# Scaling and summing the read-out heads: from GpSimd and VectorE to ScalarE, with the norms folded into one epsilon

## The chip, the cores and the metric

The kernel runs on one core of a Trainium2 chip (trn2). The metric is device time in microseconds (us) of one execution. Three runs of the kernel before took 1538.91 to 1539.33 us, with a median of 1539.05.

The engines are named as the profile names them: PE (TensorE's matmuls; PEld its weight loads), DVE (VectorE), ACT (ScalarE), POOL (GpSimd) and SP (SyncE, which issues DMAs here).

## The reference, cut to what matters

There are 16 sequences of 256 tokens with 128 features. An attention layer with a recurrent state (8 heads, keys of 64, values of 128) is followed by a layer norm, a routed feed-forward part (8 experts) and another layer norm. What the change touches is how the state is read and normed:

```python
q = q / (jnp.linalg.norm(q, axis=-1, keepdims=True) + EPS)
k = k / (jnp.linalg.norm(k, axis=-1, keepdims=True) + EPS)
...
out = jnp.einsum('bhdv,bhd->bhv', s, qt)
...
y = y * jax.lax.rsqrt(jnp.mean(y * y, axis=-1, keepdims=True) + EPS) * w_hn
y = y.reshape(B, T, H * DV)
gate = jax.nn.sigmoid(jax.nn.silu(x @ w_u1 + b_u1) @ w_u2 + b_u2)
y = x + y @ w_out * gate
```

The kernel reads the state with the raw query, so y has to be divided by the query's norm (nrm) before the mean square is taken, or the norm has to be folded in: with r the raw read, y = r / nrm, and y * rsqrt(mean(y^2) + EPS) is r * rsqrt(mean(r^2) + EPS * nrm^2).

## The kernel before, in words

The 256 tokens of each sequence are cut into 8 chunks of 32 tokens (512 rows a chunk). All engines run one written-out program, chunk by chunk, each in its own fixed order; semaphores tie them together. While chunk c is in its state loop, the next chunk's decays and first keys are prepared; the head of the layer (gate, feed-forward, routing) for the chunk before runs in the triangular solve of chunk c.

Three stages of a chunk matter.

- **The front** works on four pairs of heads. For each pair p, ScalarE's `keys` (L873) copies k and q from PSUM to SBUF, `factors` (L920) takes eight exponentials of differences that GpSimd has made (`differences`, L727), and `squares` (L887) squares k and q for the norms. VectorE's `leaf_products`, `cross_products` and `end_products` (L1596 to L1640) multiply keys and factors; PE multiplies the results (`leaves`, `crosses`), turns the ends and sums the squares. The k and q banks are shared, so PE can make pair p+1's keys only after ScalarE has squared pair p's. In the same stretch ScalarE takes the rsqrt for the next chunk's input (`rsqrt_x`, L824), behind the exponentials of the fourth pair, and VectorE's `convolve` (L1493) needs it. The last two groups of reads of the chunk before are turned and projected here too.
- **The solve** (L1710) is VectorE's triangular elimination, together with the next chunk's membrane recurrence.
- **The state loop** has 8 tiles i (4 groups g of 128 rows, two halves q = i % 2 of four heads each). On PE (L1418 to L1457) a tile is: the product w; pieces of the next chunk's decays; `predict` of tile i+1 and `read_state` of tile i; at tiles 3 and 5 the first `turn` of group 0 or 1; at tiles 4 and 6 a `project`; the first half of `delta` of tile i-1; `read_chunk` of tile i, which completes the read in bank y; the second half of the delta; at tiles 3 and 5 the second `turn`. The delta of tiles 2g and 2g+1 waits until w of tile 2g+1 is copied out. On ScalarE (L1026 to L1061) a tile is: copy w; at tiles 3 and 5 copy the first turned half; drain the read y into `ysb` (L1050); copy the second turned half; square the drained tile of 512 columns into `ysq` (L1057); at even tiles `read_rstd` (L911: Ln and Exp on 8 columns) of the group before; the next chunk's decays, at tile 4 among them the long Ln of 2048 columns (L869). At tile 7 the next chunk's first keys come ahead of w, and the next chunk's first factors between w and the read.

How a group's reads are normed before: VectorE's `sum_squares` (L1762) reduces the four squared heads of each tile to `yss`, one tile late; `sum_read` (L1668) multiplies the eight sums by q2 = 1 / (128 nrm^2); ScalarE makes yr = exp(-0.5 ln(yss + EPS)); GpSimd's `scale_read` (L745) multiplies yr by 1 / nrm (L750) and then the whole group in `ysb` (128 x 1024) by yr (L753). PE's `turn` (L1321) of either half waits for that one signal, `yn_ready`. GpSimd's order in a chunk is: load x; scale the last group of the chunk before; differences of pairs 2 and 3; clear tu; xsum; scale groups 0 and 1; differences of the next chunk's pair 0; scale group 2; differences of its pair 1; keep h; scatter.

Of the kernel before, what the change touches and what calls it, by code (L numbers as in the profile page):

```python
# [26 lines left out]
P = 128  # L27
# [416 lines left out]
def attention(nc, a, hd, slot_d, zeroed, ctx, sb, sem):  # L444
# [56 lines left out]
    cvec, q2 = sb("cvec", [P, UN]), sb("q2", [P, UN])  # L501
# [78 lines left out]
    ysum_step, yn_ready = sig("ysum_step", TILES), sig("yn_ready", NG)  # L580
    yr_ready, ysq_ready = sig("yr_ready", NG), sig("ysq_ready", TILES)
# [109 lines left out]
    def _(pool):  # L691
# [53 lines left out]
        def scale_read(c, g, now):  # L745

            pool.wait_ge(yrs_ready.sem, yrs_ready.at(c, g + 1))
            settle(now)
            by2 = yr[:, :].rearrange("p (h a) -> p h a", h=2)
            pool.tensor_tensor(by2, by2, inv[:, 1, :].rearrange("p (a g h) -> p g h a", g=NG, h=2)[:, g, :, :],  # L750
                               ALU.mult).then_inc(yr_ready.sem, 1)
            pool.wait_ge(yr_ready.sem, yr_ready.at(c, g + 1))
            pool.tensor_tensor(ysb[:, g % 2, :, :], ysb[:, g % 2, :, :],  # L753
                               yr[:, :].unsqueeze(2).broadcast_to([P, H, DV]), ALU.mult).then_inc(yn_ready.sem, 1)

# [8 lines left out]
        def body(c, nxt, last):  # L764
            if nxt:
                load_x(nxt)
            if last:
                scale_read(last, NG - 1, c)
# [15 lines left out]
            scale_read(c, 0, c)  # L784
            scale_read(c, 1, c)
            if nxt:
                early_differences(nxt, 0, c)
            scale_read(c, 2, c)
            if nxt:
                early_differences(nxt, 1, c)  # L790
                pool.wait_ge(d_ready.sem, d_ready.at(nxt, 2))
                keep_h(nxt, c)
# [19 lines left out]
        iterations(pool, first, body, lambda c: scale_read(c, NG - 1, c))  # L812

    @block.scalar
    def _(act):
# [95 lines left out]
        def read_rstd(c, g):  # L911

            act.wait_ge(yss_ready.sem, yss_ready.at(c, g + 1))
            if g or later(c):
                act.wait_ge(yn_ready.sem, yn_ready.at(c, g) if g else yn_ready.at(c, NG, 1))
            act.activation(yr[:, :], yss[:, :], ACT.Ln, bias=eps_t[:, 0:1]).then_inc(ylog.sem, 1)
            act.wait_ge(ylog.sem, ylog.at(c, g + 1))
            act.activation(yr[:, :], yr[:, :], ACT.Exp, scale=-0.5).then_inc(yrs_ready.sem, 1)  # L918

# [38 lines left out]
        def body(c, nxt, last):  # L958
            keys(c, 1)
            if last:  # L960
                read_rstd(last, NG - 1)
# [3 lines left out]
            squares(c, 1)  # L965
            for p in range(2, HP):
                factors(c, p)
                ends_turned(c, p - 2)
                if nxt:
                    (square_x, rsqrt_x)[p - 2](nxt)  # L970
                if last:
                    turned(last, NG - 4 + p, 3 - p)
                keys(c, p)
                squares(c, p)
                if last and p == 2:
                    projected(last, NG - 2)
# [49 lines left out]
            for i in range(TILES):  # L1026
# [18 lines left out]
                if i in PROJECTIONS:  # L1045
# [5 lines left out]
                               ACT.Copy).then_inc(by.drained.sem, 1)  # L1051
                if i in TURNS:
                    turned(c, TURNS[i], 1)
                act.wait_ge(by.drained.sem, by.emptied(c, f"y{i}"))
                if i:
                    act.wait_ge(ysum_step.sem, ysum_step.at(c, i))
                act.activation(ysq[:, :, :], ytile, ACT.Square).then_inc(ysq_ready.sem, 1)  # L1057
                if i % 2 == 0 and i:
                    read_rstd(c, i // 2 - 1)
# [5 lines left out]
        def finish(c):  # L1065
            for q in range(2):
                turned(c, NG - 2, q)
            projected(c, NG - 2)
            read_rstd(c, NG - 1)
            for q in range(2):  # L1070
                turned(c, NG - 1, q)
            projected(c, NG - 1)
# [26 lines left out]
    def _(pe):  # L1099
# [221 lines left out]
        def turn(c, g, q):  # L1321

            pe.wait_ge(yn_ready.sem, yn_ready.at(c, g + 1))
# [163 lines left out]
    def _(dve):  # L1487
# [180 lines left out]
        def sum_read(c, g):  # L1668

            dve.wait_ge(ysum_step.sem, ysum_step.at(c, 2 * g + 2))  # L1670
            dve.tensor_tensor(by2(yss), by2(yss), of_group(q2[:, :], g), ALU.mult).then_inc(yss_ready.sem, 1)

        def unit_rows_of(c, p):
# [6 lines left out]
            if p == 2 and later(c):  # L1680
                dve.wait_ge(ysum_step.sem, ysum_step.at(c, TILES, 1))
            dve.transpose(unit_rows[p], a3.rearrange("p u i -> p (u i)")).then_inc(turn_ready.sem, 1)

        def norms(c):

            dve.wait_ge(norm_step.sem, norm_step.at(c, 2))
            if later(c):
                dve.wait_ge(yn_ready.sem, yn_ready.at(c, NG, 1))
# [7 lines left out]
            dve.tensor_scalar(q2[:, :], sqn[:, 1, :], 1.0 / DV, None, ALU.mult).then_inc(norm_step.sem, 1)  # L1696
# [87 lines left out]
        def body(c, nxt, last):  # L1784
# [28 lines left out]
            for i in range(TILES):  # L1813
# [4 lines left out]
                if i:  # L1818
                    sum_squares(c, i - 1)
# [15 lines left out]
            sum_squares(c, TILES - 1)  # L1835
# [420 lines left out]
```

## Time and profile before

| | |
|---|---|
| median of 3 runs | 1539.05 us (1538.91 to 1539.33) |
| the profiled execution's own time | 1541.68 us |
| its span, first to last instruction | 1539.9 us |
| mean granted PE clock | 0.880 |
| PE / PEld busy | 1219.8 / 775.6 us |
| DVE busy | 1155.4 us |
| ACT busy | 691.4 us |
| POOL busy | 362.6 us |

All rows come from one profiled execution. Busy time leaves out register, branch, semaphore and DMA-issuing instructions. A row of the timeline has the start in us from the span's start, the duration in us (of the first to the last, where xN says that N were merged), the engine, the line, the operation, out<-in with their shapes, and in brackets the idle time of the engine before it with what ended it. PEclk is the granted TensorE clock as a share of full speed. The matmuls' ends are modelled. The eight chunks repeat one pattern; the rows below are those of one chunk in the middle (the state loop that begins at 677.95 us and the front of the chunk behind it).

### The profile page before, as it was taken

To read this page: it belongs to the slowest core of one execution; us is meant where nothing else is said; L and a number is where in the kernel's file an instruction comes from. 1 tells how busy PE (TensorE), PEld (TensorE's weight loads), DVE (VectorE), ACT (ScalarE), POOL (GpSimd) and SP (SyncE) were. 2 spreads that over 40 slices of the span, in tenths; PEclk is the share of its full clock that TensorE was granted. 3 is DMA by queue.
4 is the path that set the end of the run, shared out by engine and by line. 5 is a ranking of instruction groups with operands and counts; after the bars stand their busy time and mean duration, and the time that the engine had idled before them with its cause. 6 is when DMAs were issued, how large, how long until landed. Compare 5 with 4: busy or idle time off the path is not lost. (4 is left out here: it accounts for less than half of the span.)

```text
span 1539.9 us, 43373 instructions
## 1 busy us (share of the span) xinstructions
PE 1219.8 (79%) x17832; PEld 775.6 (50%) x17832; DVE 1155.4 (75%) x3084; ACT 691.4 (45%) x1535; POOL 362.6 (24%) x321
## 2 busy tenths in 40 slices
PE   2376797879887988889888978798878887765895
PEld 0132374447443664357445744475546653642794
DVE  4585878797879588888888887869787897314674
ACT  4253245524544256435543465235543554332673
POOL 1220035001800054004500270007100530020243
PEclk8587898989889798999899989789899989986898
DMA  8996000100010100110110001000001001122234
GB/s 229 300 298 180 22 10 9 36 21 10 23 36 1 27 19 16 28 26 6 30 28 22 10 22 36 21 10 23 25 13 31 21 11 20 29 59 90 84 95 146
DMA packets 129029, 81.66 MB, mean 53 GB/s; under 512 B 75201, under 2 KB 119553, under 8 KB 128834
## 3 DMA queue, kind: packets, MB, share of 16 engines
q1 hardware_dynamic: 125378, 69.94, 17.2%
q0 software_dynamic: 3456, 8.95, 1.8%
q8 instruction: 143, 2.34, 0.7%
q14 instruction: 52, 0.43, 0.1%
HBM read 27.72 MB, written 51.15 MB: 51 GB/s over the span
## 5 line engine op out<-in xcount | busy, mean ns | idle before, releaser
L750 POOL TENSOR_TENSOR yr<-yr,inv 128x8 f32<-128x8 f32 x32 | 9.9, 308 | 647.0 <-ACT yr L918 646.9
L1777 DVE SCALAR_TENSOR_TENSOR state<-state,gam,ps 128x128 f32<-128x128 f32 x448 | 119.7, 340 | 22.6 <-PE ps L1302 22.6
L1728 DVE TENSOR_TENSOR nv<-kq,kq_blk 128x31 f32<-128x31 f32 (+15 forms) x248 | 114.2, 461 | 7.2 <-DVE kend L345 0.5
L1412 PE MATMUL ps<-wv,ident 128*128 128x512 f32 x192 | 113.3, 691 | 2.4 <-DVEq L1739 2.4
L1734 DVE TENSOR_TENSOR kq<-kq,nv 128x31 f32<-128x31 f32 (+15 forms) x248 | 89.9, 363 | 1.1
L1318 PE MATMUL ps<-wv,hv 128*128 128x512 f32 x128 | 77.3, 690 | 12.9 <-ACT yt L943 6.7
L1340 PE MATMUL ps<-yt,wout 128*128 128x128 f32 x512 | 80.2, 321 | 8.1 <-ACT yt L900 7.6
L236 PE MATMUL ps<-eleaf,wf 128*128 128x512 f32 x112 | 58.8, 650 | 34.3 <-DVEq L1739 23.6
L1175 PE MATMUL ps<-r,headind 128*16 128x512 f32 x64 | 45.8, 808 | 48.5 <-ACT w L894 26.2
L1050 ACT ACTIVATE ysb<-ps 128x512 f32<-128x512 f32 x64 | 38.1, 595 | 97.7 <-PE ps L1281 97.7
L1340 PEld LDWEIGHTS ps<-yt,wout 128*128 128x128 f32 x512 | 73.4, 229 | 13.0 <-ACT yt L900 8.5
L1608 DVE TENSOR_TENSOR kq_leaf<-kq,eleaf 128x1024 f32<-128x1024 f32 x32 | 45.5, 1421 | 39.4 <-ACT kq L885 31.0
L1302 PE MATMUL ps<-w,kend_t 32*64 32x128 f32 x1792 | 73.3, 279 | 1.3 <-issue 1.3
L1223 PE MATMUL ps<-kq_pair 64*32 64x32 f32 x2048 | 56.0, 202 | 22.6 <-DVE ab L1661 15.3
L1530 DVE SCALAR_TENSOR_TENSOR mem<-residue,mem 128x64 f32<-128x64 f32 x256 | 72.7, 284 | 1.3
L1281 PE MATMUL ps<-w,ab 32*32 32x128 f32 x2048 | 71.4, 278 | 1.2 <-ACT w L1039 0.9
L1252 PE MATMUL ps<-state,kq_start 64*32 64x128 f32 x2048 | 71.5, 279 | 0.9 <-DVEq L1739 0.9
L1266 PE MATMUL ps<-state,kq_start 64*32 64x128 f32 x2048 | 71.5, 279 | 0.0
L1223 PEld LDWEIGHTS ps<-kq_pair 64*32 64x32 f32 x2048 | 47.2, 107 | 45.9 <-issue 40.1
L1527 DVE SCALAR_TENSOR_TENSOR residue<-mem 128x64 f32<-128x64 f32 x248 | 69.0, 278 | 1.1
L1224 PE MATMUL ps<-kq_blk 64*32 64x32 f32 x2048 | 55.7, 196 | 14.8 <-issue 14.7
L1412 PEld LDWEIGHTS ps<-wv,ident 128*128 128x128 f32 x192 | 40.4, 222 | 52.6 <-issue 49.5
(316 smaller groups left out, 3204.9 us busy)
## 6 DMA issues: line engine op xcount, KB each, us to landing
slot_d<-row SPq DMA_DIRECT2D x16, 2064.0 KB, 22.0
xin<-slot_d SPq DMA_DIRECT2D x39, 129.0 KB, 2.2
a_d<-yt SPq DMA_DIRECT2D x8, 512.0 KB, 2.6
kq_blk<-a_d SPq DMA_DIRECT2D x32, 128.0 KB, 3.0
u_d<-kq SPq DMA_DIRECT2D x8, 512.0 KB, 2.9
ub<-u_d SPq DMA_DIRECT2D x128, 32.0 KB, 2.0
wall<-in_w SPq DMA_DIRECT2D x8, 512.0 KB, 8.5
xt<-in_xT POOLq DMA_DIRECT2D x8, 256.0 KB, 3.5
```

Of the source, the lines that this page charges most:

```text
L1223: pe.matmul(o1[part, :, u, :, :], kq_pair[rows, 0, t:t + CH], second, start=True, stop=True)
L1252: m = pe.matmul(bp.t[CH * b4:CH * b4 + CH, DV * hp:DV * hp + DV], kq_start[rows, hp, 0, CH * b:CH * b + CH], state[rows, hp, b, :], start= ...
L1266: m = pe.matmul(by.t[CH * b4:CH * b4 + CH, DV * hp:DV * hp + DV], kq_start[rows, hp, 1, CH * b:CH * b + CH], state[rows, hp, b, :], start= ...
L1281: m = pe.matmul(by.t[part, DV * hp:DV * hp + DV], ab[part, hp, 1, 2 * g + h2, :], w[part, i % 3, hp, :], start=False, stop=(hp == HP - 1))
L1302: m = pe.matmul(banks[j].t[DK * h2:DK * h2 + DK, o:o + DV], kend_t[part, g, hp, DK * h2:DK * h2 + DK], w[part, (2 * g + h2) % 3, hp, :], s ...
L1318: pe.matmul(bv.t[:, :], hv[:, P * g:P * g + P], wv[:, 512 * q:512 * q + 512], start=True, stop=True).then_inc(bv.full.sem, 1)
L1340: m = pe.matmul(b.t[:, 0:P], wout[:, head_at(hh), :], yt[:, hh, :], start=(hh == 0), stop=(hh == H - 1))
L1412: pe.matmul(bw.t[:, :], ident[:, :], wv[:, 0:512], start=True, stop=True)
L1530: dve.scalar_tensor_tensor(out=now, in0=residue[:, :], scalar=-DECAY, in1=now, op0=ALU.mult, op1=ALU.add).then_inc(rec_step, 1)
L1728: dve.tensor_tensor(prod, tu[:, 0:n, j:j + 1].broadcast_to([P, n, m]), na[:, j + 1:CH, j].unsqueeze(1).broadcast_to([P, n, m]), ALU.mult). ...
L1734: i = dve.tensor_tensor(tu[:, 0:n, j + 1:CH], tu[:, 0:n, j + 1:CH], prod, ALU.subtract)
L1777: k = dve.scalar_tensor_tensor(out=state[:, hp, b, :], in0=state[:, hp, b, :], scalar=gam[:, hp, b:b + 1], in1=banks[j].t[:, DV * x:DV * x ...
```

## The change

- ScalarE squares the drained read head by head, in four activations of 128 columns that also write the sum of each into a column of `yss`; VectorE's `sum_squares` is gone.
- The query norm is folded in: VectorE's `norms` makes eps_q = (EPS nrm) nrm in place of q2, and `sum_read` makes yss / 128 + eps_q. `read_scale` (before: `read_rstd`) takes Ln without a bias and Exp; the result is the whole scale.
- ScalarE scales the read head by head, in place, with the scale as pointer operand: `scale_read` of half q of group g, four activations. Group g's first half is done in tile 2g+2, its second in tile 2g+3, each after that tile's squares. The last group's two halves are done in the next chunk's front, after the squares of pair 1, and in `finish` for the last chunk. GpSimd scales nothing any more.
- `read_scale` of the group before now stands between the drain of an even tile and its squares. At tiles 3 and 5 the copy of the second turned half moves behind the squares and the scaled copies.
- `yn_ready` counts halves; PE's turn of half q waits for its own half.
- In the front, `keys` of pair 2 moves ahead of `factors` of pair 2 on ScalarE.

```diff
@@ GpSimd
-        def scale_read(c, g, now):
...
-            pool.tensor_tensor(by2, by2, inv[:, 1, :].rearrange("p (a g h) -> p g h a", g=NG, h=2)[:, g, :, :],
-                               ALU.mult).then_inc(yr_ready.sem, 1)
-            pool.wait_ge(yr_ready.sem, yr_ready.at(c, g + 1))
-            pool.tensor_tensor(ysb[:, g % 2, :, :], ysb[:, g % 2, :, :],
-                               yr[:, :].unsqueeze(2).broadcast_to([P, H, DV]), ALU.mult).then_inc(yn_ready.sem, 1)
...
-            if last:
-                scale_read(last, NG - 1, c)
...
-            scale_read(c, 0, c)
-            scale_read(c, 1, c)
             if nxt:
                 early_differences(nxt, 0, c)
-            scale_read(c, 2, c)
-            if nxt:
                 early_differences(nxt, 1, c)
@@ ScalarE
-        def read_rstd(c, g):
+        def read_scale(c, g):
 
             act.wait_ge(yss_ready.sem, yss_ready.at(c, g + 1))
             if g or later(c):
-                act.wait_ge(yn_ready.sem, yn_ready.at(c, g) if g else yn_ready.at(c, NG, 1))
-            act.activation(yr[:, :], yss[:, :], ACT.Ln, bias=eps_t[:, 0:1]).then_inc(ylog.sem, 1)
+                act.wait_ge(yn_ready.sem, yn_ready.at(c, 2 * g) if g else yn_ready.at(c, 2 * NG, 1))
+            act.activation(yr[:, :], yss[:, :], ACT.Ln).then_inc(ylog.sem, 1)
             act.wait_ge(ylog.sem, ylog.at(c, g + 1))
             act.activation(yr[:, :], yr[:, :], ACT.Exp, scale=-0.5).then_inc(yrs_ready.sem, 1)
 
+        def scale_read(c, g, q):
+
+            act.wait_ge(yrs_ready.sem, yrs_ready.at(c, g + 1))
+            for h in range(4 * q, 4 * q + 4):
+                y = ysb[:, g % 2, h, :]
+                m = act.activation(y, y, ACT.Copy, scale=yr[:, h:h + 1])
+            m.then_inc(yn_ready.sem, 1)
...
             squares(c, 1)
+            if last:
+                scale_read(last, NG - 1, 0)
+                scale_read(last, NG - 1, 1)
             for p in range(2, HP):
+                if p == 2:
+                    keys(c, p)
                 factors(c, p)
                 ends_turned(c, p - 2)
...
-                keys(c, p)
+                if p > 2:
+                    keys(c, p)
                 squares(c, p)
...
                                ACT.Copy).then_inc(by.drained.sem, 1)
+                act.wait_ge(by.drained.sem, by.emptied(c, f"y{i}"))
+                if q == 0 and i == 0 and later(c):
+                    act.wait_ge(ylog.sem, ylog.at(c, NG, 1))
+                if q == 0 and i:
+                    read_scale(c, g - 1)
+                    act.wait_ge(ylog.sem, ylog.at(c, g))
+                for hp in range(HP):
+                    m = act.activation(ysq[:, hp, :], ytile[:, hp, :], ACT.Square,
+                                       accum_out=yss[:, 4 * q + hp:4 * q + hp + 1])
+                m.then_inc(ysq_ready.sem, 1)
+                if i >= 2:
+                    scale_read(c, (i - 2) // 2, i % 2)
                 if i in TURNS:
                     turned(c, TURNS[i], 1)
-                act.wait_ge(by.drained.sem, by.emptied(c, f"y{i}"))
-                if i:
-                    act.wait_ge(ysum_step.sem, ysum_step.at(c, i))
-                act.activation(ysq[:, :, :], ytile, ACT.Square).then_inc(ysq_ready.sem, 1)
-                if i % 2 == 0 and i:
-                    read_rstd(c, i // 2 - 1)
@@ PE
-            pe.wait_ge(yn_ready.sem, yn_ready.at(c, g + 1))
+            pe.wait_ge(yn_ready.sem, yn_ready.at(c, 2 * g + q + 1))
@@ VectorE
-            dve.wait_ge(ysum_step.sem, ysum_step.at(c, 2 * g + 2))
-            dve.tensor_tensor(by2(yss), by2(yss), of_group(q2[:, :], g), ALU.mult).then_inc(yss_ready.sem, 1)
+            dve.wait_ge(ysq_ready.sem, ysq_ready.at(c, 2 * g + 2))
+            dve.scalar_tensor_tensor(out=by2(yss), in0=by2(yss), scalar=1.0 / DV, in1=of_group(eps_q[:, :], g),
+                                     op0=ALU.mult, op1=ALU.add).then_inc(yss_ready.sem, 1)
...
-            if later(c):
-                dve.wait_ge(yn_ready.sem, yn_ready.at(c, NG, 1))
...
-            dve.tensor_scalar(q2[:, :], sqn[:, 1, :], 1.0 / DV, None, ALU.mult).then_inc(norm_step.sem, 1)
+            dve.scalar_tensor_tensor(out=eps_q[:, :], in0=nrm[:, 1, :], scalar=EPS, in1=nrm[:, 1, :], op0=ALU.mult,
+                                     op1=ALU.mult).then_inc(norm_step.sem, 1)
...
-        def sum_squares(c, n):
...
-            dve.tensor_reduce(yss[:, 4 * (n % 2):4 * (n % 2) + 4], ysq[:, :, :], AX.X,
-                              ALU.add).then_inc(ysum_step.sem, 1)
...
-                if i:
-                    sum_squares(c, i - 1)
                 if i and i % 2 == 0:
                     sum_read(c, i // 2 - 1)
...
-            sum_squares(c, TILES - 1)
             sum_read(c, NG - 1)
```

## Rows read from the trace of the kernel before

**Rows 1.** The page's busy time of each engine (us, share of the span, instructions)

```profile
PE 1219.8 (79%) x17832; PEld 775.6 (50%) x17832; DVE 1155.4 (75%) x3084; ACT 691.4 (45%) x1535; POOL 362.6 (24%) x321
```

**Rows 2.** Two stretches: us, busy PE PEld DVE ACT POOL, PEclk, DMA, GB/s

```profile
677.95:728.36 50.41, 48.03 (x1084) 38.20 (x1082) 39.97 (x109) 25.15 (x51) 14.02 (x13) 1.00 0.06 10
...
737.21:782.25 45.04, 36.50 (x719) 21.58 (x719) 40.45 (x65) 25.83 (x55) 17.55 (x13) 0.81 0.07 19
```

**Rows 3.** PE in order of time in the loop: start, us, what [idle before]

```profile
696.51 0.66 PE L1328 MATMUL ps<-ident,ysb 128*128 128x128 f32 x4 [0.72 <-POOL ysb L753]
...
699.32 0.66 PE L1328 MATMUL ps<-ident,ysb 128*128 128x128 f32 x4
...
711.90 0.68 PE L1302 MATMUL ps<-w,kend_t 32*64 32x128 f32 x16
...
725.12 1.15 PE L1302 MATMUL ps<-w,kend_t 32*64 32x128 f32 x32
```

**Rows 4.** ScalarE in order of time in the loop, same chunk

```profile
698.85 0.60 ACT L1050 ACTIVATE ysb<-ps 128x512 f32<-128x512 f32 x1 [1.05 <-PE ps L1281]
...
708.79 0.21 ACT L918 ACTIVATE yr<-yr 128x8 f32<-128x8 f32 x1
...
708.90 1.90 ACT L869 ACTIVATE mem<-mem 128x2048 f32<-128x2048 f32 x1
...
710.82 0.58 ACT L1039 ACTIVATE w<-ps 128x512 f32<-128x512 f32 x1
...
724.22 0.60 ACT L1039 ACTIVATE w<-ps 128x512 f32<-128x512 f32 x1 [0.29 <-PE ps L1435]
...
728.01 0.58 ACT L1050 ACTIVATE ysb<-ps 128x512 f32<-128x512 f32 x1
...
729.64 0.59 ACT L894 ACTIVATE w<-ps 128x512 f32<-128x512 f32 x1
```

**Rows 5.** ScalarE's 128x128 activations: one without, four with a pointer operand

```profile
705.66 0.28 ACT L909 ACTIVATE attn<-ps 128x128 f32<-128x128 f32 x1 [4.05 <-PE ps L1340]
...
795.94 1.12 ACT L943 ACTIVATE yt<-ps,nrm 128x128 f32<-128x128 f32 x4
```

**Rows 6.** The groups by line: VectorE's reduce of the squares

```profile
L1767 DVE TENSOR_REDUCE yss<-ysq 128x4 f32<-128x512 f32 x64 | 43.4, 678 | 5.1 <-ACT yr L916 2.6 <-ACT ysq L1057 2.4
```

**Rows 7.** VectorE in order of time in the front

```profile
737.21 1.22 DVE L1632 TENSOR_TENSOR kq_start<-kq,mem 128x1024 f32<-128x1024 f32 x1
...
740.19 2.38 DVE L1610 TENSOR_TENSOR km<-kq,dleaf 128x512 f32<-128x512 f32 x1
...
755.43 1.23 DVE L1608 TENSOR_TENSOR kq_leaf<-kq,eleaf 128x1024 f32<-128x1024 f32 x1 [3.33 <-ACT kq L885]
...
756.57 0.69 DVE L1610 TENSOR_TENSOR km<-kq,dleaf 128x512 f32<-128x512 f32 x1
...
764.59 0.75 DVE L1503 SCALAR_TENSOR_TENSOR hn<-xt,wnorm,xsq 128x512 f32<-128x512 f32 x1
```

**Rows 8.** ScalarE in order of time in the front

```profile
749.53 0.63 ACT L926 ACTIVATE eleaf<-dleaf 128x512 f32<-128x512 f32 x1 [6.91 <-POOL dend L733]
...
759.10 0.28 ACT L909 ACTIVATE attn<-ps 128x128 f32<-128x128 f32 x1 [2.73 <-PE ps L1340]
...
763.76 0.63 ACT L829 ACTIVATE xsq<-xsq 128x512 f32<-128x512 f32 x1
```

**Rows 9.** PE in order of time in the front

```profile
742.18 1.89 PE L1175 MATMUL ps<-r,headind 128*16 128x512 f32 x2 [3.29 <-ACT r L894]
...
749.08 1.02 PE L1163 MATMUL ps<-h,wq 128*128 128x512 f32 x2
```

More of the change, by code:

```diff
@@ L500, in attention @@
     sqn = sb("sqn", [P, 2, UN])
-    cvec, q2 = sb("cvec", [P, UN]), sb("q2", [P, UN])
+    cvec, eps_q = sb("cvec", [P, UN]), sb("eps_q", [P, UN])
     state = sb("state", [P, HP, NB, DV])
@@ L579, in attention @@
     yss_ready, ylog, yrs_ready = sig("yss_ready", NG), sig("ylog", NG), sig("yrs_ready", NG)
-    ysum_step, yn_ready = sig("ysum_step", TILES), sig("yn_ready", NG)
-    yr_ready, ysq_ready = sig("yr_ready", NG), sig("ysq_ready", TILES)
+    yn_ready = sig("yn_ready", 2 * NG)
+    ysq_ready = sig("ysq_ready", TILES)
     ones_made = sem("ones_made")
@@ L743, in early_differences @@
             differences(c, p)
-        def scale_read(c, g, now):
-            pool.wait_ge(yrs_ready.sem, yrs_ready.at(c, g + 1))
-            settle(now)
-            by2 = yr[:, :].rearrange("p (h a) -> p h a", h=2)
-            pool.tensor_tensor(by2, by2, inv[:, 1, :].rearrange("p (a g h) -> p g h a", g=NG, h=2)[:, g, :, :],
-                               ALU.mult).then_inc(yr_ready.sem, 1)
-            pool.wait_ge(yr_ready.sem, yr_ready.at(c, g + 1))
-            pool.tensor_tensor(ysb[:, g % 2, :, :], ysb[:, g % 2, :, :],
-                               yr[:, :].unsqueeze(2).broadcast_to([P, H, DV]), ALU.mult).then_inc(yn_ready.sem, 1)
         def keep_h(c, now):
@@ L810, in first @@
             keep_h(c, c)
-        iterations(pool, first, body, lambda c: scale_read(c, NG - 1, c))
+        iterations(pool, first, body)
     @block.scalar
@@ L960, in body @@
             if last:
-                read_rstd(last, NG - 1)
+                read_scale(last, NG - 1)
             factors(c, 1)
@@ L1068, in finish @@
             projected(c, NG - 2)
-            read_rstd(c, NG - 1)
+            read_scale(c, NG - 1)
+            for q in range(2):
+                scale_read(c, NG - 1, q)
             for q in range(2):
@@ L1680, in unit_rows_of @@
             if p == 2 and later(c):
-                dve.wait_ge(ysum_step.sem, ysum_step.at(c, TILES, 1))
+                dve.wait_ge(ysq_ready.sem, ysq_ready.at(c, TILES, 1))
             dve.transpose(unit_rows[p], a3.rearrange("p u i -> p (u i)")).then_inc(turn_ready.sem, 1)
@@ L1760, in residual @@
                               ALU.subtract).then_inc(bp.drained.sem, 1)
-        def sum_squares(c, n):
-            dve.wait_ge(ysq_ready.sem, ysq_ready.at(c, n + 1))
-            if n % 2 == 0 and (n or later(c)):
-                dve.wait_ge(ylog.sem, ylog.at(c, n // 2) if n else ylog.at(c, NG, 1))
-            dve.tensor_reduce(yss[:, 4 * (n % 2):4 * (n % 2) + 4], ysq[:, :, :], AX.X,
-                              ALU.add).then_inc(ysum_step.sem, 1)
         def add_delta(c, n):
```

## The prediction

> **What bounds the kernel now.** I read the page's busy shares first, then the stretches of one chunk, then the instructions of that chunk in order of time, engine by engine. The shares [rows 1] show ScalarE as the engine with room (45%) and PE and VectorE as the full ones. One chunk of the eight stands for the rest; its stretches [rows 2] say more. In the state loop (677.95 to 728.36 us) PE is busy for 48.03 of 50.41 us at a granted clock of 1.00: PE's order bounds the loop, ScalarE has 25 us free in it, VectorE 10. From the end of the loop to the triangular solve ("the front", 737.21 to 782.25) VectorE is busy for 40.45 of 45.04 us, and PE's granted clock falls to 0.81. So time taken from VectorE or GpSimd in the loop is worth little; what delays PE there counts in full, and the front hangs on whatever VectorE waits for.
>
> **The change, part by part.**
>
> *Prices.* A set of four scaled copies (a head each, with a pointer as scale) is like the four value rows: 1.12 us [rows 5], and the next instruction starts 0.1 earlier, as Exp and the long Ln behind it show (708.79 and 708.90 [rows 4]), so 1.04 in a sequence. A set of four squares with sums isn't in the trace. From below it is four 128x128 activations of 0.28 [rows 5] that overlap by 0.1: 0.8 to 0.9 us. From above each is followed by a second instruction that stores the sum, as long as the small Exp (0.21 [rows 4]) and without overlap: 4 x 0.49 = 1.96. I take a second instruction at the small Exp's distance to its follower, 0.11 to 0.13: 1.4 us, since the rest of ScalarE's work overlaps like that. The old Square of 512 columns took 0.52 in a sequence. So a tile costs ScalarE 1.4 + 1.04 - 0.52 = 1.9 us more: 64 tiles, some 123 us, and its busy time goes from 691 to about 815.
>
> The Trainium skill, "ScalarE: Activation LUTs", section "What ACT_TABLE_LOAD costs", has 186 ns + 0.833 ns per column for an ACTIVATE with immediates, 93 ns for a pointer operand and 93 ns of overlap, and no price for an accumulator output. By it four squares without their sums are 4 x 293 less 3 x 93, 0.89 us, an estimate, and the sum would be that of the rival with cheap squares, 1571 us. No row here shows an accumulator output, so the rows can't say which holds.
>
> *Removed.* VectorE loses 64 reduces of 0.68 us [rows 6], GpSimd its 32 scalings. sum_read and the eps_q line keep the size of what they replace: nothing. GpSimd's queue has only the differences, h's copy, the scatter's issues and the load of x left; all come earlier, the two DMA issues too, and nothing waits longer for them. SP's queue isn't touched.
>
> *Tile 3, the second turn.* PE turned reads 4 to 7 of group 0 at 699.32 without a wait, 0.47 after ScalarE began to drain tile 3 at 698.85 [rows 3, 4]. Now that turn waits for the second scaled set, which ScalarE does after the drain (0.6) and tile 3's squares (1.4): 698.85 + 0.6 + 1.4 + 1.1 + 0.1 of hand-overs = 702.05, so 2.7 us late. Behind it on PE stand tile 4's w product and everything after; PE has no slack to give. Ahead of it 1.2 comes back: the first turn's wait of 0.72 on GpSimd [rows 3], and one reduce in front of a VectorE result that PE takes. Net +1.5.
>
> *Tile 5's w.* ScalarE copies w of tile 5 after tile 4's squares, scaled copies and the long Ln of 1.90 [rows 4]: +1.9. The copy had ended at 711.40, PE's delta that needs it came at 711.90 [rows 3]; 0.5 is slack, so +1.4.
>
> *Tile 5, the second turn* repeats tile 3: +2.7, together +5.6.
>
> *Tiles 6 and 7.* The next chunk's keys and w of tile 7 stand behind tile 6's set: +1.9, of which the 0.3 between the copy's end (724.82) and PE's delta at 725.12 [rows 3, 4] and some waiting for PE is free: together +6.6. Then the eight exponentials of the next chunk's first pair (3.3 us, between the w copy at 724.22 and tile 7's read at 728.01 [rows 4]) and the read of tile 7, whose squares and copies add 1.9 again ahead of the squares of the next keys: these ended at 730.23 (729.64 + 0.59 [rows 4]) and now end at about 738.7, +8.5.
>
> *The front.* VectorE begins it with kq_start at 737.21 [rows 7], 8.9 behind PE's end of the loop [rows 2], so of itself it would absorb much. But the chain is now ScalarE and PE in turn: squares, PE's products and the second pair's keys (four pairs of 1.02 and a copy, 4.6 us; 1.7 more if the granted clock falls to the 1.2 GHz level, as it had after the 3.29 us wait at 742.18, where a pair took 1.89 [rows 9]), Ln and Exp 0.5, eight exponentials 3.3, one copy and two squares 1.6, then PE's way to the third pair's keys (742.18 to 750.10 before; 6.6 at full clock). That gives third keys at 755 to 758 instead of 750.10.
>
> *Third pair's keys ahead of the exponentials.* VectorE's wait of 3.33 us for them at 755.43 [rows 7] would go, and so would most of what GpSimd's scaling costs it (km took 2.38 against 0.69 undisturbed [rows 7]). What is late next: the convolution at 764.59 starts right behind the rsqrt's Exp of 763.76 [rows 7, 8], which ScalarE does behind the fourth pair's exponentials; VectorE's gain ends there. And the third exponentials, which had waited 6.91 for GpSimd's differences at 749.53 [rows 8], now stand behind the keys: they start at 756 to 758.5. From there to the fourth pair it was 9.7; less the two key copies and part of the 2.73 wait at 759.10 [rows 8], 7.3 to 8.8. The rsqrt and the convolution come +5 to +7.4 late; I take +6.4. The eight scaled copies of the last group sit in ScalarE's wait for PE and cost nothing there; without that wait they would cost 2.1. All after the convolution is the same work, later.
>
> *The last chunk* has no next one: two late turns, w of tile 7, tile 7's squares and copies, about +8.
>
> *Sum.* 7 x 6.4 + 8 = +53 against the profiled execution's 1541.68 (span 1539.9 and 1.8 around it): 1594.5. The median of the runs, 1539.05, is 2.6 below that execution, so 1592.
>
> **The rivals.**
>
> *The front absorbs the loop's loss.* VectorE stands 8.9 us behind PE there (728.36 to 737.21), and has 3.33 of wait and GpSimd's interference to give back. If squares cost 0.9, a path with five square sets loses 5 x 0.5 less; if PE also keeps its clock and the second chain through ScalarE finds its keys waiting, some 2 us more: +2 a chunk, 7 x 2 + 5 = +19, 1558. For it: the waits are in the rows. Against it: the chain over ScalarE doesn't run through VectorE's waits.
>
> *The squares are cheap* (0.9), all else as forecast: 5 x 0.5 less a chunk and 3 in the last, 53 - 20.5 = 32, 1571. *They are dear* (1.96): 5 x 0.56 more a chunk and 2.5 in the last, 53 + 22 = 75, 1614. Nothing in the rows tells these from 1.4; they are the ends of that price.
>
> *Faster.* ScalarE does it all in its 25 free us of the loop, and the two turns find their reads scaled. This decides if squares and copies of a tile end within the 0.5 to 0.7 us that PE needs from the drain's start to the turn plus what PE still waits for. Then per chunk the two waits on GpSimd (1.4), a reduce in PE's way (0.6) and about 3 of VectorE's front go: 5 x 7 = -35, 1504. Against it: one set of copies alone has 1.12 us.
>
> *No change.* Late turns and gains cancel, 1539.
>
> **How the numbers follow.** Forecast, squares near 1.4: 0.45. Cheap 0.18, dear 0.10, absorbed 0.12, faster 0.11, no change 0.04. The predicted time is the forecast's 1592. The range takes in the absorbed, cheap and dear cases with 3 us below the first: 1555 to 1614; the faster case and no change, 0.15 together, are left out. A difference under 0.2% (3 us) can't be told from none. Slower 0.85, same 0.04, faster 0.11.
>
> **What would show it.** PE's turns of tiles 3 and 5 wait 2 to 3 us for ScalarE's copies of ysb; PE's delta of tile 5 waits for w; the loop takes 56 to 58 us instead of 50.4; ScalarE's busy time is near 815; the third pair's wait on keys at VectorE is gone, and one for the rsqrt or eleaf stands in its place; the front's PE clock isn't higher. The forecast is wrong if the loop is no longer than before, or if the front shortens by as much as the loop grows.

## The result and the profile after

The changed kernel takes 1638.01 us in the median of 4 runs (1628.52 to 1641.26); the kernel before, run beside it, 1538.98 (1524.38 to 1539.33, 4 runs). The ratio is 1.0665, with a 95% interval of 1.0616 to 1.0713: slower, by almost twice what was forecast (+99 instead of +53 us). Ratios here and below are those on record for the fast executions, and can differ a little from the quotient of two medians (1.0643 here). The profiled execution took 1637.76 us, its span 1636.0.

The page's busy line of the kernel after, to be held against [rows 1]:

```profile
PE 1255.9 (77%) x17832; PEld 801.3 (49%) x17832; DVE 1079.1 (66%) x3020; ACT 803.0 (49%) x2239; POOL 245.7 (15%) x257
```

ScalarE gains 112 us of work, VectorE and GpSimd lose 76 and 117, and PE, with the same 17832 matmuls, is busy for 36 us more: the first sign that its clock has changed. The same chunk's stretches in the kernel after (columns as in [rows 2]): its loop, three pieces of 4 us behind the first late turn, and the front up to the convolution; last, three pieces of the loop two chunks later, two around the same turn and one further on.

```profile
705.24:769.02 63.78, 55.77 (x1084) 44.40 (x1083) 35.58 (x101) 34.85 (x120) 13.35 (x14) 0.87 0.09 20
728.00:732.00 4.00, 4.00 (x44) 3.89 (x46) 0.00 (x0) 1.19 (x2) 0.00 (x0) 0.61 0.02 4
732.00:736.00 4.00, 4.00 (x71) 3.48 (x64) 1.64 (x6) 0.00 (x0) 0.00 (x0) 0.50 0.00 0
736.00:740.00 4.00, 4.00 (x56) 3.47 (x58) 0.00 (x0) 0.28 (x1) 0.00 (x0) 0.61 0.01 4
...
769.02:805.99 36.97, 27.15 (x507) 14.60 (x508) 27.07 (x50) 24.73 (x66) 9.51 (x8) 0.86 0.01 2
...
1080.00:1084.00 4.00, 1.87 (x29) 1.87 (x29) 1.72 (x7) 2.96 (x13) 0.00 (x0) 1.00 0.20 32
1084.00:1088.00 4.00, 4.00 (x89) 3.78 (x87) 1.64 (x6) 0.31 (x1) 0.00 (x0) 1.00 0.02 4
...
1100.00:1104.00 4.00, 2.95 (x16) 2.73 (x20) 2.84 (x9) 1.69 (x6) 3.06 (x3) 0.50 0.02 4
```

The loop is 13.4 us longer than in [rows 2]: PE stands idle 8.0 us where it was 2.4, and is busy 7.7 us longer with the same matmuls, at a granted clock of 0.87 instead of 1.00. It is the slowest of the seven loops that have a next chunk. PE in order of time, with the idle time ahead of each in brackets [rows 3]:

```profile
727.80 0.66 PE L1333 MATMUL ps<-ident,ysb 128*128 128x128 f32 x4 [2.58 <-ACT ysb L908]
...
734.45 3.78 PE L1345 MATMUL ps<-yt,wout 128*128 128x128 f32 x16
...
746.30 1.15 PE L1307 MATMUL ps<-w,kend_t 32*64 32x128 f32 x16 [1.83 <-ACT w L1036]
...
752.51 0.91 PE L1333 MATMUL ps<-ident,ysb 128*128 128x128 f32 x4 [2.56 <-ACT ysb L908]
...
757.04 2.05 PE L1345 MATMUL ps<-yt,wout 128*128 128x128 f32 x16
...
765.78 1.15 PE L1307 MATMUL ps<-w,kend_t 32*64 32x128 f32 x32 [0.64 <-ACT w L1036]
...
1082.13 0.66 PE L1333 MATMUL ps<-ident,ysb 128*128 128x128 f32 x4 [2.58 <-ACT ysb L908]
```

The four waits in this chunk are the forecast's own: both second turns (L1333), the delta that needs w of tile 5, the one that needs w of tile 7. What it had not priced follows the first: from 728 to 740 PE is granted 0.50 to 0.61, its 1.2 GHz level most of the time, and the projection at 734.45 takes 3.78 us; the next one, at full clock, 2.05. Two chunks later the same turn waited the same 2.58 us (1082.13) and the clock stayed at 1.00 (the rows of 1080 to 1088); there it fell later, behind the delta (0.50 in the row of 1100). Over the seven loops of this trace the granted clock fell during the wait or within 2 us of its end at three of the seven second turns of tile 3 (2.58 us each) and at six of the seven deltas (1.83); the second turn of tile 5 came at full clock in two loops only and lost it in both.

ScalarE's work on one tile, in order of time, and its new groups by line (us in all, mean ns):

```profile
708.93 0.31 ACT L1056 ACTIVATE ysq<-ysb 128x128 f32<-128x128 f32 x1
709.15 0.19 ACT L1056 ACTIVATION_READ_ACCUMULATOR ysq<-ysb 128x1 f32 x1
709.24 0.29 ACT L1056 ACTIVATE ysq<-ysb 128x128 f32<-128x128 f32 x1
...
710.12 1.13 ACT L847 ACTIVATE mem<-mem 128x512 f32<-128x512 f32 x2
```

```profile
L908 ACT ACTIVATE ysb<-ysb,yr 128x128 f32<-128x128 f32 x256 | 80.1, 389 | 0.0
L1056 ACT ACTIVATE ysq<-ysb 128x128 f32<-128x128 f32 x256 | 75.5, 296 | 1.3
L1056 ACT ACTIVATION_READ_ACCUMULATOR ysq<-ysb 128x1 f32 x256 | 47.7, 186 | 0.0
```

A square with its sum is two instructions, as the forecast had it; a head takes 0.29 to 0.31 us from start to start, a set 1.19 (708.93 to 710.12).

The front in the kernel after, ScalarE and then VectorE [rows 7, 8]:

```profile
784.04 2.44 ACT L908 ACTIVATE ysb<-ysb,yr 128x128 f32<-128x128 f32 x8
790.63 0.60 ACT L868 ACTIVATE kq<-ps 128x512 f32<-128x512 f32 x1 [4.14 <-PE ps L1168]
791.43 0.60 ACT L868 ACTIVATE kq<-ps 128x512 f32<-128x512 f32 x1 [0.20 <-PE ps L1168]
791.92 0.62 ACT L917 ACTIVATE eleaf<-dleaf 128x512 f32<-128x512 f32 x1
...
800.56 0.28 ACT L892 ACTIVATE attn<-ps 128x128 f32<-128x128 f32 x1 [2.78 <-PE ps L1345]
800.74 0.62 ACT L917 ACTIVATE eleaf<-dleaf 128x512 f32<-128x512 f32 x1
```

```profile
792.63 1.43 DVE L1613 TENSOR_TENSOR kq_leaf<-kq,eleaf 128x1024 f32<-128x1024 f32 x1 [2.16 <-ACT eleaf L917]
...
803.00 0.69 DVE L1645 TENSOR_TENSOR kend<-kq,dend 128x512 f32<-128x512 f32 x1 [4.00 <-PE ps L1355]
...
805.99 0.75 DVE L1508 SCALAR_TENSOR_TENSOR hn<-xt,wnorm,xsq 128x512 f32<-128x512 f32 x1 [0.24 <-ACT xsq L812]
```

ScalarE no longer waits for GpSimd's differences [rows 8], but for PE's keys, with the exponentials queued behind them; VectorE's 3.33 us [rows 7] have become 2.16 for eleaf and 4.00 for PE's turned ends.

### The profile page after: what moved, and what is told of

Same layout as the page of the kernel before. It is cut to its first block and busy times, and to the rows that moved or that the text cites. A ratio compares the mean times of both kernels' runs of the same rounds, so it can differ in the third digit from the quotient of the medians.

```text
span 1636.0 us, 43863 instructions
## 1 busy us (share of the span) xinstructions
PE 1255.9 (77%) x17832; PEld 801.3 (49%) x17832; DVE 1079.1 (66%) x3020; ACT 803.0 (49%) x2239; POOL 245.7 (15%) x257
## 5 line engine op out<-in xcount | busy, mean ns | idle before, releaser
L733 POOL TENSOR_TENSOR dleaf<-mem 128x512 f32<-128x512 f32 x32 | 33.2, 1037 | 835.7 <-DVE mem L1597 697.7
L1345 PE MATMUL ps<-yt,wout 128*128 128x128 f32 x512 | 84.3, 332 | 27.3 <-ACT yt L883 27.3
L1345 PEld LDWEIGHTS ps<-yt,wout 128*128 128x128 f32 x512 | 77.7, 240 | 33.1 <-ACT yt L883 28.6
L1613 DVE TENSOR_TENSOR kq_leaf<-kq,eleaf 128x1024 f32<-128x1024 f32 x32 | 44.5, 1389 | 70.4 <-ACT eleaf L917 39.2
L1180 PE MATMUL ps<-r,headind 128*16 128x512 f32 x64 | 48.1, 845 | 54.7 <-ACT w L877 40.0
L1333 PE MATMUL ps<-ident,ysb 128*128 128x128 f32 x256 | 47.3, 313 | 50.9 <-ACT ysb L908 44.2
L1047 ACT ACTIVATE ysb<-ps 128x512 f32<-128x512 f32 x64 | 38.1, 596 | 93.0 <-PE ps L1286 93.0
L868 ACT ACTIVATE kq<-ps 128x512 f32<-128x512 f32 x64 | 37.0, 592 | 90.1 <-PE ps L1168 90.1
L908 ACT ACTIVATE ysb<-ysb,yr 128x128 f32<-128x128 f32 x256 | 80.1, 389 | 0.0
L1257 PE MATMUL ps<-state,kq_start 64*32 64x128 f32 x2048 | 77.5, 295 | 1.0 <-DVEq L1744 1.0
L1056 ACT ACTIVATE ysq<-ysb 128x128 f32<-128x128 f32 x256 | 75.5, 296 | 1.3
L1271 PE MATMUL ps<-state,kq_start 64*32 64x128 f32 x2048 | 75.1, 288 | 0.0
L1307 PEld LDWEIGHTS ps<-w,kend_t 32*64 32x64 f32 x1792 | 52.5, 136 | 37.9 <-issue 36.3
```

Of the source, the lines that this page charges most:

```text
L908: m = act.activation(y, y, ACT.Copy, scale=yr[:, h:h + 1])
L1056: m = act.activation(ysq[:, hp, :], ytile[:, hp, :], ACT.Square, accum_out=yss[:, 4 * q + hp:4 * q + hp + 1])
L1257: m = pe.matmul(bp.t[CH * b4:CH * b4 + CH, DV * hp:DV * hp + DV], kq_start[rows, hp, 0, CH * b:CH * b + CH], state[rows, hp, b, :], start= ...
L1271: m = pe.matmul(by.t[CH * b4:CH * b4 + CH, DV * hp:DV * hp + DV], kq_start[rows, hp, 1, CH * b:CH * b + CH], state[rows, hp, b, :], start= ...
L1307: m = pe.matmul(banks[j].t[DK * h2:DK * h2 + DK, o:o + DV], kend_t[part, g, hp, DK * h2:DK * h2 + DK], w[part, (2 * g + h2) % 3, hp, :], s ...
L1345: m = pe.matmul(b.t[:, 0:P], wout[:, head_at(hh), :], yt[:, hh, :], start=(hh == 0), stop=(hh == H - 1))
```

## The experiments

The stages of every profile, worked out from the starts of ScalarE's drains of tile 0 and tile 7 and of VectorE's convolution: a loop runs from the first to the last drain of a chunk (mean of the seven chunks that have a next one), the front from the last drain to the convolution (mean of six), "between" is all from a last drain to the next chunk's first (sum of seven). Each row comes from one profiled execution.

| kernel | ratio to before (95%) | loop | last loop | front | between |
|---|---|---|---|---|---|
| before | 1 | 46.9 | 35.4 | 36.6 | 809.8 |
| after | 1.0665 (1.0616 to 1.0713) | 56.7 | 45.6 | 38.1 | 824.4 |
| e1_fill | 1.0476 (1.0389 to 1.0562) | 53.9 | 41.8 | 38.1 | 821.9 |
| e2_later_turns | 1.0260 (1.0155 to 1.0364) | 49.3 | 39.2 | 38.1 | 810.6 |
| e3_keys_back | 1.0406 (1.0310 to 1.0502) | 56.3 | 45.6 | 33.2 | 783.2 |
| e4_keys_alone | 1.0085 (1.0036 to 1.0133) | 47.0 | 37.8 | 37.0 | 800.2 |
| e5_sums_alone | 0.9882 (0.9820 to 0.9944) | 45.7 | 34.6 | 34.6 | 782.4 |
| e6_scaling_alone | 1.0194 (1.0129 to 1.0258) | 55.7 | 41.6 | 32.4 | 764.3 |
| e7_later_and_back | 0.9951 (0.9913 to 0.9989) | 49.2 | 37.4 | 33.5 | 779.0 |
| e8_reordered | 0.9890 (0.9819 to 0.9960) | 47.2 | 37.2 | 31.6 | 766.8 |
| e9_sums_early_squares | 0.9939 (0.9903 to 0.9974) | 45.7 | 34.2 | 35.5 | 809.2 |
| e10_fill_and_back | 1.0160 (1.0113 to 1.0207) | 53.2 | 42.7 | 33.8 | 771.4 |

"Between" holds the solve as well, where the clock differs from chunk to chunk: in the profile before alone a chunk's part is 113 to 124 us (the last, 105, apart). A few tens of us in that sum prove nothing; loop and front are steadier. The kernel before stood at medians of 1529 to 1536 us beside the experiments and 1539 beside the changed kernel, so ratios are compared, not times.

**Filler matmuls ahead of the waits (e1_fill).** This is the changed kernel, in which PE multiplies something it throws away while it would wait.

```diff
+ if g < 2 and q:        # second turn of groups 0 and 1
+     for k in range(2): pe.matmul(b.t[:, :], ident[:, :], wv[:, 0:512], start=True, stop=True)
  pe.wait_ge(yn_ready.sem, yn_ready.at(c, 2 * g + q + 1))
...
+ if n == 4:             # the delta that needs w of tile 5
+     for k in range(2): pe.matmul(banks[0].t[:, :], ident[:, :], wv[:, 0:512], start=True, stop=True)
```

> The changed kernel with two filler products of 128x512 on PE ahead of each of its three waits for ScalarE in the loop (the second turns of tiles 3 and 5, and the delta of tile 5 that needs w). The waits stay, filled with work. Theory A (the waits cost twice, once as idle time and once by the lower granted clock behind them): the clock in the loop is 1.00 again, tiles 3 to 5 take 18.9 us in every chunk (18.9 to 24.7 in the changed kernel), tiles 5 to 7 about 18.3 instead of 19.5, 20 us less in all: about 1615 us. Rival B (the clock is a by-product, the loop hangs on ScalarE alone): clock up, time within 5 us of 1638.

It took 1603.51 us (1599.85 to 1610.92), 0.019 (some 29 us) below the ratio of the changed kernel, with more work in it. Theory A holds, with a gain above its 20 us. Two loops of it, and PE at both second turns in one:

```profile
522.60:575.70 53.10, 50.54 (x1053) 38.14 (x1053) 33.84 (x98) 34.06 (x118) 13.54 (x14) 1.00 0.07 15
695.10:748.20 53.10, 50.54 (x1053) 38.14 (x1053) 33.84 (x98) 34.05 (x118) 13.53 (x14) 1.00 0.07 15
```

```profile
714.72 0.66 PE L1339 MATMUL ps<-ident,ysb 128*128 128x128 f32 x4 [0.67 <-ACT ysb L908]
...
733.45 0.66 PE L1339 MATMUL ps<-ident,ysb 128*128 128x128 f32 x4 [0.67 <-ACT ysb L908]
```

With PE kept at work the clock is 1.00 and a loop 53.1 us (53.1 to 53.9 in six of seven) instead of 54.7 to 60.5. The first loop, 57.5 us, began at the lower clock, ahead of its fillers, which lifts the table's mean to 53.9. ScalarE's scaled copies come no sooner: the turn of tile 3 stands 19.6 us behind the first drain, 19.5 in the changed kernel. So at full clock the waits themselves, or the fillers in their place, cost 6.2 over before's 46.9, and the clock's share of the changed kernel's 56.7 is about the other 3.6.

**Turns a tile later (e2_later_turns).** This is the changed kernel with the turns in tiles 4 and 6 and the projections in 5 and 7.

```diff
- TURNS, PROJECTIONS = {3: 0, 5: 1}, {4: 0, 6: 1}
+ TURNS, PROJECTIONS = {4: 0, 6: 1}, {5: 0, 7: 1}
```

> The changed kernel with PE's turns of groups 0 and 1 one tile later (tiles 4 and 6 instead of 3 and 5, the projections at 5 and 7), so that both halves are scaled when PE comes to them. Theory A (the loss in the loop is PE's two waits on the second scaled half, with the clock behind them): no wait on the scaled copies at the turns, 2 x 2.6 us a chunk and the clock's share less, some 60 us: about 1578 us; what is left is ScalarE's late copies of w. Rival B (ScalarE's whole order in a tile is too long, wherever PE turns): the time moves from the turns to the copies of w and of the turned halves, at most 15 us less: 1623 or more.

It took 1564.00 us (1562.16 to 1584.79), less than either theory had. PE in order of time; `issue` in brackets is idle time for which the profile shows no releaser:

```profile
702.03 0.66 PE L1333 MATMUL ps<-ident,ysb 128*128 128x128 f32 x4
...
704.84 0.66 PE L1333 MATMUL ps<-ident,ysb 128*128 128x128 f32 x4
...
717.67 0.68 PE L1307 MATMUL ps<-w,kend_t 32*64 32x128 f32 x16 [1.40 <-issue]
...
728.32 0.68 PE L1307 MATMUL ps<-w,kend_t 32*64 32x128 f32 x16 [1.56 <-issue]
...
734.26 1.02 PE L1180 MATMUL ps<-r,headind 128*16 128x512 f32 x2 [3.17 <-ACT w L877]
```

The turns wait for nothing, and most of the loop's loss (9.8 down to 2.4 us a chunk) is gone with one line changed. ScalarE's work is the same: it was late, not long.

**Third pair's keys back behind its exponentials (e3_keys_back).**

```diff
  for p in range(2, HP):
-     if p == 2:
-         keys(c, p)
      factors(c, p)
...
-     if p > 2:
-         keys(c, p)
+     keys(c, p)
      squares(c, p)
```

> The changed kernel with the third pair's keys copied behind that pair's exponentials again, as before. Theory A (in the changed kernel ScalarE waits 4.1 us for these keys with the exponentials ready to run, and the rsqrt that the convolution needs stands behind them): the convolution 3 to 4.5 us earlier a chunk, 20 to 30 us less: about 1612 us. Rival B (the move is worth VectorE's 3.3 us wait): 20 us more, about 1658.

It took 1593.44 us (1582.16 to 1599.69): by the two ratios, whose intervals don't overlap, the move costs the changed kernel some 40 us, more than expected. ScalarE in the front of this kernel:

```profile
764.36 2.44 ACT L908 ACTIVATE ysb<-ysb,yr 128x128 f32<-128x128 f32 x8
766.69 0.62 ACT L917 ACTIVATE eleaf<-dleaf 128x512 f32<-128x512 f32 x1
...
771.47 1.07 ACT L868 ACTIVATE kq<-ps 128x512 f32<-128x512 f32 x2
...
775.80 0.28 ACT L892 ACTIVATE attn<-ps 128x128 f32<-128x128 f32 x1 [2.29 <-PE ps L1342]
```

The exponentials run right behind the scaled copies, in the time in which PE makes the keys, and the keys are then copied without a wait. In the changed kernel that time is the wait of 4.14 us. The front is 4.8 us shorter, 3.3 shorter even than before. That fits GpSimd's earlier differences: the scaling alone (e6, below) shortens it by 4.2. But PE's granted clock in this front is higher too, 0.89 where it was 0.81, and no run parts the two; nor is the scaling the only source, since the sums alone (e5) shorten the front by 2.0.

**The key move alone (e4_keys_alone).** The same order in the kernel before.

> The kernel before with the third pair's keys copied ahead of its exponentials and nothing else of the change. Theory A (the rsqrt behind the fourth pair's exponentials is late next): VectorE's 3.3 us wait for the keys goes, a wait of 3 us for the rsqrt takes its place, time within 4 us of before, 1539. Rival B (the wait is on the path): 3.3 us in each of six or seven chunks, about 1518.

It took 1540.81 us (1529.46 to 1552.97, 10 runs): slightly slower. ScalarE, then VectorE, in its front:

```profile
737.02 0.60 ACT L885 ACTIVATE kq<-ps 128x512 f32<-128x512 f32 x1 [6.72 <-PE ps L1166]
...
738.31 0.62 ACT L926 ACTIVATE eleaf<-dleaf 128x512 f32<-128x512 f32 x1
```

```profile
749.66 0.69 DVE L1643 TENSOR_TENSOR kend<-kq,dend 128x512 f32<-128x512 f32 x1 [2.51 <-PE ps L1353]
...
752.56 0.75 DVE L1506 SCALAR_TENSOR_TENSOR hn<-xt,wnorm,xsq 128x512 f32<-128x512 f32 x1 [0.15 <-ACT xsq L829]
```

VectorE's 3.33 us are gone and 2.51 for the turned ends stand in their place; the convolution still stands behind the rsqrt. The front is 0.4 us longer, within its spread: here the differences came as late as the keys, so there was no cover to lose.

**Sums alone and scaling alone (e5_sums_alone, e6_scaling_alone).** The change's two halves, each with the keys in the order of before. The first keeps the squares with sums and eps_q and gives the scaling back to GpSimd, one multiply a group (L750's factor is inside yr already), with the copy of the second turned half ahead of the squares as before; the second keeps one Square of 512 columns and VectorE's reduce, and eps_q too.

```diff
+ pool.wait_ge(yrs_ready.sem, yrs_ready.at(c, g + 1))      # first half
+ pool.tensor_tensor(ysb[:, g % 2, :, :], ysb[:, g % 2, :, :],
+                    yr[:, :].unsqueeze(2).broadcast_to([P, H, DV]), ALU.mult).then_inc(yn_ready.sem, 1)
...
+ act.activation(ysq[:, :, :], ytile, ACT.Square).then_inc(ysq_ready.sem, 1)      # second half
+ if q == 0 and i: read_scale(c, g - 1)
+ if i >= 2: scale_read(c, (i - 2) // 2, i % 2)
```

> The kernel before with the sums of squares on ScalarE and the norms folded into eps_q, but GpSimd still scaling a group in one multiply; key copies in the order of before. Theory A (the loss is made where PE waits for ScalarE's scaled copies and loses its clock there, and by the key move): no turn waits for ScalarE, the loop stays within 1 us of before's 47 us (first read to last read), VectorE loses 64 reduces: 1515 to 1535 where before is 1529, say 1525. Rival B (the squares with sums on ScalarE are the costly half, as they stand ahead of w and of the exponentials): the loop grows by 3 us or more, 1550 to 1570.

> The kernel before with the scaling alone moved to ScalarE; squares in one instruction and the sums on VectorE as before; key copies in the order of before. Theory A: the second turns of tiles 3 and 5 wait for one Square (0.5) and one scaled set (1.2), some 1.9 us instead of 2.6, and the clock falls behind some of these waits: loop 50 to 54 us instead of 47, front 2 to 3 us shorter without GpSimd's scaling: 1535 to 1575, say 1555. Rival B (only the squares matter): loop as before, front shorter, 1510 to 1525.

The sums alone took 1512.49 us (1498.49 to 1518.32), 1.2% faster than before and a little faster than theory A had; the scaling alone took 1561.41 (1558.48 to 1566.06), as theory A had it, though its loop of 55.7 us is above the 50 to 54 expected. PE's longest wait in a loop of the first, and two loops of it by stretch:

```profile
689.24 0.68 PE L1302 MATMUL ps<-w,kend_t 32*64 32x128 f32 x16 [0.88 <-ACT w L1035]
```

```profile
659.80:705.40 45.60, 44.16 (x1036) 36.03 (x1041) 33.68 (x98) 27.94 (x99) 13.99 (x11) 1.00 0.05 9
816.60:862.10 45.50, 44.06 (x1034) 35.93 (x1041) 33.58 (x98) 27.84 (x98) 13.94 (x11) 1.00 0.06 10
```

A second turn in each of two loops of the second, then the same two loops by stretch:

```profile
539.41 0.66 PE L1327 MATMUL ps<-ident,ysb 128*128 128x128 f32 x4 [1.94 <-ACT ysb L909]
...
718.31 0.66 PE L1327 MATMUL ps<-ident,ysb 128*128 128x128 f32 x4 [1.94 <-ACT ysb L909]
```

```profile
520.20:571.30 51.10, 44.31 (x1038) 36.19 (x1041) 37.93 (x105) 29.91 (x69) 12.46 (x13) 1.00 0.06 13
681.40:735.70 54.30, 47.47 (x1038) 38.79 (x1041) 38.06 (x105) 29.97 (x69) 13.37 (x14) 0.94 0.09 22
```

The squares cost PE 0.88 us in one place and save more; the loss is the scaling's, by the 1.94 us forecast and, where the clock fell behind it (54.3 against 51.1 us with the same waits of 1.94, 1.55 and 1.94), by 3 more. The two halves and the key move make 1.6% one by one (-1.2, +1.9 and +0.85), and 6.65% together, some 77 us more. By the table, an estimate, three parts make up most of it. About 17 us lie in the loops, where the squares lengthen the scaling's wait from 1.94 to 2.58. About 31 are the key move, which costs 4.8 us a front instead of 0.4 once the scaling has taken away the lateness that hid it. About 20 lie in the front, which the halves shorten by 2.0 and 4.2 alone, but by 3.3 together (e3); why these two gains don't add is not shown.

**Both repairs, then two more steps (e7_later_and_back, e8_reordered).** The edits of e2 and e3 together; and with them ScalarE's order in tile 7:

```diff
- factors(nxt, 0)
+ factors(nxt, 0, between=lambda: projected(c, PROJECTIONS[i], last))   # behind the third exponential
...
  act.wait_ge(by.drained.sem, by.emptied(c, f"y{i}"))
+ if nxt and i == TILES - 1:
+     squares(nxt, 0)                                                   # before: behind the tile's squares and copies
```

> The changed kernel with both repairs: turns and projections a tile later, third pair's keys behind its exponentials. Theory A (loop and front are two separate losses): the gains of the two repairs add, 66 and 37 us off 1631 (1.0665 of 1529): 1515 to 1540, say 1527, loop about 49 us and front about 33 us. Rival B (both repairs shorten one chain, so that the second finds a part already gone): 1545 to 1565.

> As the one above, and on ScalarE in tile 7 the second projection's copy between the third and fourth of the eight exponentials, and the squares of the next keys right behind the read of tile 7, ahead of its own squares and scaled copies. Theory A: PE's wait of 1.56 ahead of the last delta goes and the 3.17 us wait for the squares of the keys falls to under 1, so some 4 us a chunk, 28 us less than the one above: 1490 to 1510, say 1500, and faster than before. Rival B (VectorE's kq_start behind the states sets the front, not the squares): within 10 us of the one above.

They took 1524.66 us (1517.56 to 1543.66, 10 runs) and 1512.66 (1498.76 to 1521.51), against 1531.26 before. The second missed both of its theories, with 12 us less than the first where A had 28 and B at most 10. PE in e8_reordered:

```profile
697.84 0.68 PE L1306 MATMUL ps<-w,kend_t 32*64 32x128 f32 x16 [1.40 <-issue]
...
710.37 1.02 PE L1179 MATMUL ps<-r,headind 128*16 128x512 f32 x2 [0.84 <-ACT w L877]
```

The gains of the two repairs add, as two separate losses would. With e8's edits, PE's wait of 1.56 ahead of the last delta is gone and that of 3.17 for the squares of the keys (both as shown under e2, and the same in e7) is 0.84: 2.0 us off a loop and 1.9 off the front, some 27 us over seven chunks by the table, of which the ratio shows 0.6%, with intervals that overlap. Arranged so, the whole change beats the kernel before by 1.1% (0.4 to 1.8), and the sums alone do so by 1.2% (0.6 to 1.8).

**Early squares on the sums alone (e9_sums_early_squares); fillers and keys back (e10_fill_and_back).** The first puts e8's second edit on e5, the second joins the edits of e1 and e3.

> The sums alone on ScalarE (GpSimd scaling), and the squares of the next keys right behind the read of tile 7, ahead of its own squares: PE's wait of 2.65 us for them falls by 1.2. Theory A (PE and ScalarE set the front): 1.2 us a chunk, 8 off the sums alone: ratio to before 0.982 to 0.985. Rival B (VectorE, which waits only 2.2 us in that front, sets it): ratio as of the sums alone, 0.986 to 0.990.

> The changed kernel with the filler matmuls ahead of PE's three waits and the third pair's keys back: what is left is the bare waits for ScalarE. Theory A: 1.0476 less the 0.026 that the keys cost: a ratio of 1.015 to 1.03, some 1560, with the loop at 53 us (clock 1.00) and the front at 33. Rival B (the fillers cost as much as the clock they hold, so little is left to add): 1.04.

The first took 1530.76 us (1512.57 to 1540.14, 12 runs) beside 1535.69 before: its front is 35.5 us, no shorter than the 34.6 without the edit, so the squares don't set it there. Its ratio, 0.9939, is above what both theories had, and no better than that of the sums alone; the two intervals overlap, and the profiles differ mostly behind the front, in the solve, so whether the edit costs anything isn't settled. The second took 1564.77 (1556.34 to 1571.08), a loop of 53.2 and a front of 33.8 as expected:

```profile
683.80:736.90 53.10, 50.53 (x1053) 38.08 (x1053) 33.79 (x98) 34.11 (x119) 13.59 (x14) 1.00 0.07 15
```

So the bare waits, without the clock's fall and the key move, and less what the shorter front gives back, leave 1.6%.

## Why the prediction was right and wrong

The direction and the places of the waits were right; the size was not, and the range ended 24 us too low. By stages, from the table: the seven loops grew by 9.8 us each (68.5) where the forecast had 6.6 at tile 7's read (46); the stretches between by 14.6 in all where it had -1.4; the last loop by 10.2 where it had 8.

- **Prices: right in sum.** A set of squares with sums measured 1.19 us (forecast 1.4, "cheap" 0.9, "dear" 1.96), a set of scaled copies 1.17 (1.04), so a tile +1.84 (1.9), and ScalarE's busy time 803 us (815). By the Trainium skill, "ScalarE: Activation LUTs", section "What ACT_TABLE_LOAD costs", 128 columns with a pointer operand take 386 ns, an estimate from its figures; the trace agrees, with 389. For the accumulator, on which it has no price, the trace shows a second instruction of 186 ns that overlaps the first.
- **Tiles 3 and 5, the waits: right in place and length, wrong in what they cost.** Waits of 2.58 and 2.56 us (2.7 forecast; the second is 2.1 in the five loops where the clock is low by then) and 1.83 at the delta of tile 5's w (1.4). This is the step that failed: "PE has no slack to give. ... Net +1.5" counted PE's idle time alone, in a loop that [rows 2] show at a clock of 1.00. The working allowed for a lower clock in the front only, behind a wait of 3.29 us that it had read there itself [rows 9], and did not carry that to the new waits of 1.8 to 2.6 us; the clock fell most often behind the delta's. With the clock held by fillers the loop grew by 6.2 to 6.3 (e1 at 1.00, e10), close to the 6.6. In part that is luck: the working gives back the first turn's wait on GpSimd at tile 3 only, though tile 5's stood in the kernel before as well (0.69 us at 711.32), and it put the delta's wait 0.4 too low. With the clock as it fell the loop grew by 9.8. That is 3.2 us a loop above the forecast, 22 of the 43 us by which the sum against the profiled execution fell short (1637.8 against 1594.5); 16 more lie between the loops, 2.2 in the last one, and 3 at the start and the end.
- **Tiles 6 and 7: right.** w of tile 7 makes PE wait 0.64; the squares of the next keys end late, and with e8's two edits together, one of which moves them forward, the front was 1.9 us shorter.
- **The front and the key move: the place right, the net 1.7 us a chunk too small.** The third pair's exponentials began 22.9 us behind the loop's end (791.92 less 769.02), within the 21 to 23.5 forecast, and the convolution stands behind the rsqrt as said. But the front grew by 1.5 instead of shrinking by 0.2, 12 us over seven chunks. In the working's own terms, the third exponentials began 0.6 us behind the middle of their range, and from them to the fourth pair's it took 8.8 us (800.74 less 791.92), the top of 7.3 to 8.8: the wait of 2.73, of which a part was to be saved, stood at 2.78. Beyond that, the working counted VectorE's 3.33 us as saved by the move; e4 shows that the move gains nothing and e3 that it costs 4.8 us a chunk, since with the differences early the exponentials would have covered ScalarE's wait for PE. One sign named ahead came out otherwise: the front's clock was higher, 0.86 against 0.81 from the loop's end to the convolution in this chunk.
- **The last chunk** was 2.2 us dearer than forecast; that fits the same clock, since 3.8 of its 10.2 went with the fillers of e1.
- **The rivals.** "The front absorbs" was right about half: without the key move the front is 3.3 us shorter than before (e3), 4.2 with the scaling alone (e6), but the key move undid it. "Faster" hung on the turn finding its reads scaled; even with the scaling alone it comes 1.94 us too early (e6).

What stays open: why the clock fell behind one wait of 2.58 us and not behind another in the same execution, and more often behind the shorter wait of 1.83, so that length alone doesn't decide it; and the spread of the solve between runs. The Trainium skill, "TensorE: Matmul & The Clock Gate", section "What's actually happening", says that the watch on PE's activity runs freely and doesn't begin anew with a kernel. By that, equal waits could fare differently; no run here shifts a wait against it, so that is not shown.

## What to carry to other kernels

Price a new wait on PE, where PE bounds, twice: its idle time, and the same work at the lower clock behind it. A run with filler matmuls tells the two apart. When work moves to an engine with room, move what consumes it as well: here the same ScalarE work cost 6.65% with the turns where they were and gained 1.1% with the turns a tile later, the keys in their old place, and a projection's copy and the next keys' squares moved forward in tile 7. And a reordering that looks neutral where an input is late can cost once that input comes early.

## What the runs showed of the hardware

In loops that run at a granted clock of 1.00, some of PE's waits for ScalarE were followed by 3 to 10 us at 0.50, the 1.2 GHz level, and others of the same length by none. In the changed kernel's trace that befell three of seven waits of 2.58 us and six of seven of 1.83; its loops thus took 54.7 to 60.5 us, six of them with the same 1041 matmuls. Behind the waits of 0.6 to 1.0 us for scaled reads or for w in the loops of the kernel before, of e5_sums_alone and, with fillers, of e1_fill, no fall followed; six of the seven loops of e1_fill stood at 0.98 to 1.00.

An activation with an accumulator output is two instructions (0.29 and 0.19 us). Four of them in a row start 0.30 us apart, as long as one activation alone takes, where the scaled copies of the same size, 0.39 us each, start 0.29 apart.
